# An expert kernel's start and end: the table of splits on GpSimd, tile 1 turned earlier, and a block end without GpSimd's drain

## The diff under test

Six things change:

- The block of engine programs is opened with `no_gpsimd_drain=True`, so that GpSimd's drain at its end is left out.
- Ahead of the first gather the wait for its index and the wait for the rows change places.
- `split_table` goes from VectorE (eight operations, in block 1) to GpSimd (ten operations, between `row_scale(0)` and `row_scale(1)`).
- Gather 3 stands behind gather 2 instead of behind `row_scale(2)`.
- Token tile 1 is turned between the two halves of block 0's gate and up product, where it was turned behind both; `tok_high(1, 1)` and `tok_low(1, 1)` move with it.
- VectorE reads expert numbers and piece bounds into registers earlier, and block 1 of its program is written out.

```diff
--- before.py
+++ after.py
@@ -346,6 +346,8 @@
         out_set = sem("out_set")
         tables = sem("tables")
         expert_places = sem("expert_places")
+        expert_set = sem("expert_set")
+        plan = sem("plan")
         tables_set = sem("tables_set")
 
         top_set = sem("top_set")
@@ -402,10 +404,11 @@
                               piece[:, :, :, 0, :].rearrange("p a g d -> p (a g) d").bitcast(F32),
                               ALU.subtract).then_inc(w_lo, 1)
 
-        def pieces_due(eng, b):
-
-            lo = PIECES
-            if later(b, 1):
+        def pieces_due(eng, b, lo=None):
+
+            if lo is None and not later(b, 1):
+                lo = PIECES
+            if lo is None:
                 lo = eng.value_load(split_t[0:1, bass.ds(b, 1)], min_val=PIECES, max_val=PIECES * E)
             hi = eng.value_load(split_t[0:1, bass.ds(b + 1, 1)], min_val=PIECES, max_val=PIECES * E)
             return lo, hi
@@ -416,7 +419,7 @@
                 with eng.Fori(lo, hi) as c:
                     split(eng, c)
 
-        block = stack.enter_context(nc.Block())
+        block = stack.enter_context(nc.Block(no_gpsimd_drain=True))
 
         @block.sync
         def _(sp):
@@ -586,19 +589,43 @@
                     out=out, out_offset=bass.IndirectOffsetOnAxis(ap=out_i[:, b:b + 1], axis=0),
                     in_=y_sb[:, b % 2, :], in_offset=None, compute_op=ALU.add).then_inc(added, 16)
 
+            def split_table():
+
+                owed, held, more = due[:, 0, 0:NBLK - 1], due[:, 1, :], due[:, 2, 0:NBLK - 1]
+                pool.wait_ge(expert_set, 1)
+                pool.tensor_scalar(due[:, 0, :], expert_f[:], -float(FULL), None, ALU.mult).then_inc(plan, 1)
+                pool.tensor_scalar(held, expert_f[:], float(PIECES), float(PIECES), ALU.mult, ALU.add).then_inc(plan, 1)
+                pool.wait_ge(plan, 2)
+                pool.tensor_tensor(due[:, 0, :], due[:, 0, :], column[0:1, :], ALU.add).then_inc(plan, 1)
+                pool.tensor_tensor(more, held[:, 1:NBLK], held[:, 0:NBLK - 1], ALU.subtract).then_inc(plan, 1)
+                pool.wait_ge(plan, 4)
+                pool.tensor_tensor(due[:, 0, :], due[:, 0, :], neg_block[0:1, :], ALU.subtract).then_inc(plan, 1)
+                pool.wait_ge(plan, 5)
+                pool.tensor_scalar(owed, owed, float(QUOTA), float(QUOTA), ALU.mult, ALU.add).then_inc(plan, 1)
+                pool.wait_ge(plan, 6)
+                pool.tensor_tensor(owed, owed, more, ALU.add).then_inc(plan, 1)
+                pool.wait_ge(plan, 7)
+                pool.tensor_scalar(owed, owed, float(PIECES), None, ALU.min).then_inc(plan, 1)
+                pool.wait_ge(plan, 8)
+                pool.tensor_tensor(owed, owed, held[:, 0:NBLK - 1], ALU.add).then_inc(plan, 1)
+                pool.wait_ge(plan, 9)
+                pool.tensor_scalar(split_t[:, 2:NBLK], due[:, 0, 1:NBLK - 1], float(PIECES * E), None, ALU.min).then_inc(tables_set, 1)
+
             pool.wait_ge(rows_spare, 32)
             pool.wait_ge(warm_i_set, 1)
             pool.indirect_dma_start(
                 out=warm_row[:], out_offset=None,
                 in_=w_gate, in_offset=bass.IndirectOffsetOnAxis(ap=warm_i[:, 0:1], axis=0)).then_inc(warm_in, 16)
+            pool.wait_ge(gather_0_set, 1)
             pool.wait_ge(rows_out, 16 * B)
-            pool.wait_ge(gather_0_set, 1)
             gather(0, gather_0[:, 0:1])
             pool.wait_ge(gather_set, 1)
             gather(1, gather_i[:, 1:2])
             row_scale(0)
+            split_table()
             row_scale(1)
             gather(2, gather_i[:, 2:3])
+            gather(3, gather_i[:, 3:4])
             row_scale(2)
             pool.wait_ge(warm_in, 16)
             pool.wait_ge(out_set, 1)
@@ -606,7 +633,8 @@
             pool.wait_ge(spare_out, 16)
             for b in range(1, NBLK):
                 if b + 2 < NBLK:
-                    gather(b + 2, gather_i[:, b + 2:b + 3])
+                    if b > 1:
+                        gather(b + 2, gather_i[:, b + 2:b + 3])
                     add_beta(b + 2)
                 add(b - 1)
                 if b + 2 < NBLK:
@@ -805,8 +833,8 @@
 
             def block_experts():
 
-                step(tables, dve.tensor_reduce(expert_f[:], past[0:1], X, ALU.add))
-                after(tables)
+                dve.tensor_reduce(expert_f[:], past[0:1], X, ALU.add).then_inc(expert_set, 1)
+                dve.wait_ge(expert_set, 1)
                 step(tables, dve.tensor_copy(expert_t[:], expert_f[:]))
 
             ctx_means(0, 0, 2)
@@ -925,43 +953,15 @@
             def expert_of(b):
                 return dve.value_load(expert_t[0:1, bass.ds(b, 1)], min_val=0, max_val=E - 1)
 
-            def split_table():
-
-                after(tables)
-                step(tables, dve.scalar_tensor_tensor(out=due[:, 0, :], in0=expert_f[:], scalar=-float(FULL), in1=column[0:1, :],
-                                                      op0=ALU.mult, op1=ALU.add))
-                step(tables, dve.tensor_scalar(due[:, 1, :], expert_f[:], float(PIECES), float(PIECES), ALU.mult, ALU.add))
-                after(tables)
-                step(tables, dve.tensor_tensor(due[:, 0, :], due[:, 0, :], neg_block[0:1, :], ALU.subtract))
-                step(tables, dve.tensor_tensor(due[:, 2, 0:NBLK - 1], due[:, 1, 1:NBLK], due[:, 1, 0:NBLK - 1], ALU.subtract))
-                after(tables)
-                step(tables, dve.scalar_tensor_tensor(out=due[:, 0, 0:NBLK - 1], in0=due[:, 0, 0:NBLK - 1], scalar=float(QUOTA),
-                                                      in1=due[:, 2, 0:NBLK - 1], op0=ALU.mult, op1=ALU.add))
-                after(tables)
-                step(tables, dve.tensor_scalar(due[:, 0, 0:NBLK - 1], due[:, 0, 0:NBLK - 1], float(QUOTA), float(PIECES), ALU.add, ALU.min))
-                after(tables)
-                step(tables, dve.tensor_tensor(due[:, 0, 0:NBLK - 1], due[:, 0, 0:NBLK - 1], due[:, 1, 0:NBLK - 1], ALU.add))
-                after(tables)
-                dve.tensor_scalar(split_t[:, 2:NBLK], due[:, 0, 1:NBLK - 1], float(PIECES * E), None, ALU.min).then_inc(tables_set, 1)
-
             def experts(b, s, last=False, ahead=True):
                 gate_half(b, s, 0)
                 act_low(b - 1, 1)
                 if not last:
                     tok_low(b + 1, 1 - s)
-                    if not later(b, 2):
-                        row_stats(2, 0)
-                    else:
-                        pieces = pieces_due(dve, b)
+                    pieces = pieces_due(dve, b)
                 gate_half(b, s, 1)
                 act_low(b, 0)
-                if not later(b, 2):
-                    row_gate(2, 0, expert_of(2))
                 weighted(b - 1, 1 - s)
-                if not later(b, 2):
-                    split_table()
-                    dve.wait_ge(tables_set, 1)
-                    pieces = pieces_due(dve, b)
                 if ahead:
                     row_all(b + 2, s, expert_of(b + 2))
                 if not last:
@@ -970,28 +970,42 @@
             tok_low(0, 0)
             row_gate(0, 0, 0)
             split_low(dve, 3)
+            own_1, own_2 = expert_of(1), expert_of(2)
 
             after(tables)
             step(tables, dve.tensor_scalar(expert_i[:], expert_t[:], 1, None, ALU.bitwise_and))
             step(tables, dve.tensor_scalar(weights_t[:], expert_f[:], float(PIECES), float(PIECES), ALU.mult, ALU.add))
             step(tables, dve.tensor_scalar(early_t[:], expert_f[:, 1:2], float(PIECES), float(GU), ALU.mult, ALU.add))
             after(tables)
+            row_centre(1, 1)
             step(tables, dve.tensor_scalar(split_t[:, 0:2], weights_t[:, 0:2], float(PIECES + QUOTA), None, ALU.max))
             after(tables)
             dve.tensor_scalar(place_t[:], expert_i[:], float(PIECES), None, ALU.mult).then_inc(expert_places, 1)
-            row_centre(1, 1)
+            tok_low(1, 1)
             gate_half(0, 0, 0)
             row_stats(1, 1)
             split_low(dve, 4)
-            tok_low(1, 1)
-            row_gate(1, 1, expert_of(1))
+            dve.wait_ge(expert_places, 1)
+            pieces_0 = pieces_due(dve, 0)
+            row_gate(1, 1, own_1)
             gate_half(0, 0, 1)
             act_low(0, 0)
             split_low(dve, PIECES - 1)
+            own_3 = expert_of(3)
             row_centre(2, 0)
-            dve.wait_ge(expert_places, 1)
-            split_due(dve, pieces_due(dve, 0), split_low)
-            experts(1, 1)
+            split_due(dve, pieces_0, split_low)
+            gate_half(1, 1, 0)
+            act_low(0, 1)
+            dve.wait_ge(tables_set, 1)
+            pieces_1 = pieces_due(dve, 1, pieces_0[1])
+            tok_low(2, 0)
+            row_stats(2, 0)
+            gate_half(1, 1, 1)
+            act_low(1, 0)
+            row_gate(2, 0, own_2)
+            weighted(0, 0)
+            row_all(3, 1, own_3)
```

(13 more changed lines are left out.)

## The program it belongs to

```python
x = x + xattn(layernorm(x), ctx, ctx, mask, gamma, beta)      # x: (8, 256, 256), ctx: (8, 77, 256)
# feed-forward on h = layernorm(x)
gate_probs = softmax(h @ w_gate)                              # 2048 tokens x 8 experts
topk_vals, topk_idx = top_k(gate_probs, 2)                    # two experts per token, normalised
gu = einsum('bsd,edh->ebsh', h, w_gate_up)                    # (8, 256, 2048)
g, u = split(gu, 2)
expert_out = einsum('ebsf,efd->ebsd', silu(g) * u, w_down)    # (8, 1024, 256)
x = x + einsum('bse,ebsd->bsd', gate_probs, expert_out)
```

## Where the time went without the edit

| | |
|---|---|
| median of 3 runs | 446.84 us (446.77 to 446.87) |
| the profiled execution's own time | 448.5 us |
| its span | 446.6 us |
| mean granted clock of TensorE | 0.986 |
| TensorE matmuls busy | 425.7 us, 95% of the span |
| VectorE busy | 305.7 us, 68% |
| ScalarE busy | 216.4 us, 48% |
| GpSimd busy | 193.3 us, 43% |

### Its profile

How to read it: one execution, slowest core, us unless ns; L and a number is a source line. 1 busy time by engine, 2 the same in 40 slices (tenths; PEclk the granted TensorE clock), 3 DMA queues, 4 the chain that set the end, 5 groups by cost and what they waited for, 6 DMA issues and landing times.

```text
span 446.6 us, 10141 instructions
## 1 busy us (share of the span) xinstructions
PE 425.7 (95%) x2356; PEld 351.7 (79%) x2356; DVE 305.7 (68%) x757; ACT 216.4 (48%) x461; POOL 193.3 (43%) x207
## 2 busy tenths in 40 slices
PE   9899889899999999999999999999999999999990
PEld 5797457688888888888888888888888888888880
DVE  4678978776787478767866567768865678746540
ACT  4686726354554366365533455545634456333330
POOL 5463122544464334644544443446633347543221
PEclk9999999899999999999999999999999999999995
DMA  7785423553455235524631225424541144211121
GB/s 209 200 252 179 175 72 112 119 174 72 99 141 128 38 72 133 151 36 122 175 73 25 30 37 153 137 72 120 129 131 25 24 112 84 42 28 24 13 26 12
DMA packets 28621, 44.17 MB, mean 99 GB/s; under 512 B 2833, under 2 KB 22219, under 8 KB 28587
## 3 DMA queue, kind: packets, MB, share of 16 engines
q1 hardware_dynamic: 20358, 32.96, 24.4%
q0 software_dynamic: 7520, 10.41, 14.3%
q10 hardware_dynamic: 709, 0.32, 0.3%
HBM read 34.04 MB, written 9.65 MB: 98 GB/s over the span
## 4 chain that ended last, share of the span: by engine, by line
PE 86%; DVE 6%; issue 2%; POOL 1%; DMA 1%; DVEq 1%; ACT 1%; POOLq 0%
PE bank L1428 45%; PE bank L1451 15%; PE bank L1453 8%; PE bank L1441 7%; PE bank L1226 2%; PE bank L1412 2%; PE bank L1272 1%; PE bank L1305 1%; PE bank L1295 1%; DMA tok<-rows_d,gather_i 1%; PE bank L1258 1%; PE bank L1498 1%; DVE x_sb L674 1%; DVE token_sel L725 1%; POOL row_rstd L578 0%
## 5 line engine op out<-in xcount | busy, mean ns | idle before, releaser
L1428 PE MATMUL bank<-w,tokT_hi 128*128 (+1 forms) x616 | 171.2, 400 | 1.6 <-DVE tokT_lo L892 0.9
L1146 ACT ACTIVATE gated<-bank,row_rstd 128x512 f32<-128x512 f32 x77 | 52.9, 687 | 177.0 <-PE bank L1428 152.9
L1428 PEld LDWEIGHTS bank<-w,tokT_hi 128*128 128x128 f32 x616 | 110.9, 190 | 23.9 <-issue 1.4
L1451 PE MATMUL bank<-w,aT_hi 128*128 (+1 forms) x304 | 116.4, 417 | 0.0
L901 DVE SCALAR_TENSOR_TENSOR act<-bank,row_rstd,gated 128x512 f32<-128x512 f32 x77 | 57.6, 748 | 78.9 <-ACT gated L1146 78.9
L585 POOL DMA_INDIRECT out<-y_sb,out_i x39 | 61.9, 1588 | 83.8 <-DVE y_sb L922 79.7
L1428 PE MATMUL bank<-w,tokT_lo 128*128 (+1 forms) x308 | 95.8, 392 | 0.0
L1453 PE MATMUL bank<-w,aT_lo 128*128 (+1 forms) x304 | 85.3, 281 | 0.0
L572 POOL TENSOR_TENSOR tok<-tok,beta_b 128x256 f32<-128x256 f32 x36 | 26.2, 729 | 102.6 <-DMA tok<-rows_d,gather_i 102.6
L1428 PEld LDWEIGHTS bank<-w,tokT_lo 128*128 128x128 f32 x308 | 58.1, 189 | 13.0
L1451 PEld LDWEIGHTS bank<-w,aT_hi 128*128 128x128 f32 x304 | 57.2, 188 | 10.7 <-issue 0.2
(11 more groups left out here) (188 smaller groups left out, 409.3 us busy)
## 6 DMA issues: line engine op xcount, KB each, us to landing
raw<-in_L_ffn_w_gate_up SPq DMA_DIRECT2D x32, 512.0 KB
raw<-in_L_ffn_w_down SPq DMA_DIRECT2D x16, 512.0 KB
rows_d<-x_sb SPq DMA_DIRECT2D x8, 265.0 KB
x_sb<-in_x SPq DMA_DIRECT2D x8, 256.0 KB, 8.1
out<-x_sb SPq DMA_DIRECT2D x8, 256.0 KB
out<-y_sb,out_i POOLq DMA_INDIRECT x39
tok<-rows_d,gather_i POOLq DMA_INDIRECT x38, 3.7
cap<-in_mask_BxSxS_ik SPq DMA_DIRECT2D x1, 462.0 KB, 7.3
```

Source lines behind the costliest of these rows:

```text
L1146: act_e.activation(gated[:, h, :], ps_g[h][:, :], ACT.Silu, scale=row_rstd[:, s:s + 1]).then_inc(gated_set, 1)
L1428: ins = pe.matmul(ps[:, :], tokens_[:, s, k, :], w.rearrange("p a g d -> p (a g) d"), start=(k == 0 and tokens_ is tokT_hi and part == 0), ...
L1451: pe.matmul(ps_y[:, :], aT_hi[:, h, c, :], w.rearrange("p a t d -> p (a t d)"), start=(h == 0 and c == 0), stop=False, skip_group_check=True)
```

## Measured

The edit saved 2.4% of the run time.

The changed kernel takes 435.75 us (median, 435.03 to 436.5), the kernel before 446.8 us beside it: ratio 0.9763, 95% interval 0.9749 to 0.9777, so 11.05 us less.

What follows compares the result with a forecast made beforehand. The prediction took the kernel as bound by TensorE from block 3 on; 446.84 - 3.8 (block 2) - 0.1 (blocks 0 and 1) - 4.0 (GpSimd's drain) = 438.9 us, range 436.3 to 441.8.

Steps and rivals of the forecast that it cites:

- The drain: At the kernel's end, leaving out GpSimd's drain was estimated to save 4.0 us, with 2 to 5.5 as bounds.
- Block 2: TensorE's idle before token tile 3's transposes and the low clock after it both go: -3.8 of 3.98 us over the pace.
- Turning tile 1 early: In blocks 0 and 1 it saves about 0.5 us on TensorE, gather 2 comes about 0.7 later; net -0.1.
- The table on GpSimd as a danger: Ten small GpSimd operations stretch, gather 2 some 3 us late, block 1 stalls, drain nearly free: about 448 us; slower 0.02.

## Afterwards

### Why the time fell by more than was forecast

The main cause of the outcome is that GpSimd's drain at the end of the block is gone, 6.5 of the 11.05 us. With the drain alone put back into the changed kernel it takes 442.76 us instead of 435.75, and in its trace 7.3 us pass between the last packet of the last scatter and the end of the span, where the changed kernel has 0.8. Second comes block 2, with some 3.8 us. The forecast was 438.9 us with 436.3 as its lower end; it gave 4.0 us to the drain and 3.8 to block 2.

- **The drain: right in kind, mis-sized, and this is what broke the range.** The forecast read the 7.35 us behind the last packet, gave 1.5 us of it to the arrival of the scatter's semaphore, some more to the closing barrier, and put the drain at 4.0 with 5.5 as the upper bound. Measured it is 6.5: arrival and barrier together take at most 0.8 us. No row names the drain, and the split of the 7.35 us was a guess. The sum with 6.5 in place of 4.0 is 436.4, just at the lower end of the range (436.3); the 0.5 us of the order of two waits, below, make it 435.9, beside the 435.75 measured. The Trainium skill, DMA: Bandwidth & Descriptors, section Anatomy of one DMA — SWDGE (gpsimd) path, puts setup and completion of such a transfer together at about 2.0 us beside its bytes, most of it behind the last byte; for the last scatter's 0.13 MB that is an estimate of 2.3 us in all. The trace differs in both. It has 3.2 us from the scatter's start (430.78) to its last packet (434.0), and, as far as the packets show the last byte, at most 0.8 us from there to the end of everything.
- **Block 2: right, and near in size, with a slip in the sum.** The forecast was that with the table of splits off VectorE, its registers read early and gather 3 sent early, TensorE's wait of 1.99 us for tile 3 and the slow product behind it (4.33 against 2.75 us, granted clock 0.57 from 86 to 90 us) would both go, -3.8 us. It took this as most of 3.98 us, the excess of 13.40 us for block 2 over the pace of 9.42; but the 13.40 run from a start in the timeline (79.07) to one in the chain (92.47), and block 3's start stands at 92.30 in the timeline. In the timeline alone block 2 took 13.23 us and takes 9.41 now (78.26 to 87.67), 3.82 less. So the excess was 3.81 and all of it is gone. The wait and the slow product are 3.57 of it; the other 0.24 is the turning of the tile itself, 0.46 us in the chain before against 0.22, which the forecast did not name. That 3.8 fits so closely is in part luck. The clock stays at 1.00. The parts are not additive. The gather put back alone costs 1.95 us, the table alone 3.13, both together 3.6, since VectorE works on the table while the gather is under way. In none of the three does the clock fall, with waits of 0.75 to 0.89 us for the tile. So neither the table nor the gather, nor both, bring the slow product back. The 3.6 us are the difference of the medians; the two profiled executions lie 2.5 us apart (438.96 and 436.5). By their traces both together are 2.48 of the 3.99 us between the first gate product and the second half of block 3; the remainder was not isolated. The early register reads are the likely holder of it: VectorE's idle time ahead of the statistics of tile 3 was 1.91 us with three reads before, and 0.69 with one read when the table alone was put back, but no run moved the reads alone.
- **The order of two waits: missed.** Exchanging the wait for the first gather's index with the wait for the rows had no term in the forecast. It brings 0.5 us by the traces: GpSimd idles 7.98 us ahead of the gather instead of 8.49, and the first gate product follows the same VectorE operation after 4.78 us instead of 5.31. With the order alone put back the kernel takes 436.23 us against 435.75, where the ranges of the two overlap. Before, the gather started at 56.70, 0.79 us after the operation that writes its index was over (55.91); now it starts 0.29 us after it (56.07 against 55.78). Eight traces agree in this: 0.79 and 0.80 us with the old order, 0.27 to 0.29 with the new one. Why the old order costs so much is not shown by the traces.
- **Turning tile 1 early: right that it brings next to nothing.** The forecast gave it 0.1 us. With it put back alone the kernel takes 435.91 us against 435.75. It makes block 1 start 0.85 us earlier (the forecast had about 0.5) and loses this at the turning of tile 2, which waits 0.34 us for its gather; up to the second half of block 3 the early turn even costs 0.5 us by the traces (31.77 against 31.28). The forecast saw gather 2 about 0.7 us later; it leaves 7.70 us after the first gate matmul (68.58 against 60.88) where it left 7.19 after it (68.72 against 61.53), so 0.5 later; with the turning alone put back it is 7.21.
- **The table on GpSimd as a danger: didn't happen.** The way to a slower end that the forecast named, with 448 us, was that the table's ten small operations would stretch and hold back gather 2, while the drain proved nearly free. They do stretch where VectorE splits weights, one of them to 0.98 us beside 0.30 to 0.43 for its like, but all are done by 65.3 us and the row scale of block 1 is due only at 66.8. With the table put back on VectorE gather 2 leaves 7.70 us after the first gate matmul, as it does with the table on GpSimd. The same shows on the row scale, 0.57 us beside other operations of VectorE (at 60.40 and 77.88) and 1.47 beside a weight split (66.93). The Trainium skill, GPSIMD Engine Reference, section Specifications, has the SBUF interfaces shared with VectorE, with contention, among others, by VectorE instructions that have two SBUF inputs. The weight split is one, and the trace agrees.
- **What is left.** From block 3 to the last sum the two profiled executions differ by 0.48 us (337.85 and 337.37), and the other variants lie at 336.83 to 337.31, in steps of about 0.5. A step of this size comes without any change of the program: with the drain alone put back, which is the same program up to there, the stretch is 336.83, 0.54 less than in the changed kernel. The extra 0.48 us of the kernel before lies at 370 to 375 us. There VectorE waits 1.47 us for a tile whose gather is late, its weight splits and the activations behind them come late, and TensorE's product and the down product behind it stretch by 0.4 us together. Whether that belongs to the execution or to the old program is not shown.

### What to carry to other kernels

Read the time between the last DMA packet and the end of the span: several microseconds with no row of any engine point at the program's closing, and here leaving out GpSimd's drain took 6.5 of 7.3. This program could leave it out because GpSimd waits for every scatter's semaphore itself. In a kernel bound by TensorE look at the start for the one block that falls behind the pace, and follow its wait to the engine that does bookkeeping in front of it; an idle engine can take the bookkeeping even if it is slower at it (the table takes 4.3 us on GpSimd and took 1.5 on VectorE). Put back each part by itself, since parts that overlap (3.13 and 1.95 alone, 3.6 together) can't be priced from their sum.

### What the runs showed that was not expected

- Without GpSimd's drain the span ends 0.8 us behind the last packet, with it 7.3.
- Waits of TensorE of 0.75, 0.81 and 0.89 us, each in a kernel of its own, left its granted clock at 1.00; the one of 1.99 us in the kernel before was followed by a stretch at 0.77 (84 to 88 us) and 0.81 (88 to 92 us).
- A wait of TensorE cost more than its length: 0.89 us of waiting came with 1.70 us from the first gate matmul to block 3's second half (33.47 against 31.77), and a gap opened in the middle of the next product, where the program reads registers.
- Two waits in one order let a gather start 0.27 to 0.29 us after its index (six traces), in the other 0.79 and 0.80 (two).
